# A new order of the steps of all engines, and the first activation table loaded at the start, in a Mamba-2 and feed-forward sandwich

### What is the reference?

```python
# per sequence: x is 512 x 256, D_INNER = 512, D_STATE = 128, 8 heads of 64, 4 taps
def _mamba2(x, ...):
    zxbcdt = x @ in_proj_w.T                       # z 512, xBC 768, dt 8 columns
    xBC = silu(causal_conv4(xBC, conv_w) + conv_b) # -> xs 512, B 128, C 128
    dt = softplus(dt + dt_bias); A = -exp(A_log); dA = exp(dt * A)
    # scan over tokens: S = dA * S + (xs * dt) outer B;  y = S @ C
    y = y + D * xs
    y = y * silu(z)
    y = y * rsqrt(mean(y * y) + 1e-05) * norm_w
    return y @ out_proj_w.T

u  = layernorm(x)
x1 = x + layernorm(u + _mamba2(u, ...))
h  = gelu(layernorm(x1) @ ternary(W1).T + b1)
out = x1 + layernorm(layernorm(x1) + h @ ternary(W2).T + b2)
```

### Which lines change?

The entries of ORDER are the same, one for one, but most stand at other places, so nearly every engine issues its steps in another order. Besides, ScalarE calls `use(EXP_LN)` before its first step; its first step with exp, "a log", then finds the set loaded. Instructions, buffers, transfers and semaphores are else the same. The number of table loads in ScalarE's order is 10 in both. The head and the end of the list:

```diff
--- before.py
+++ after.py
@@ -36,79 +36,79 @@
 ORDER = [
     ("ln1 first", 0), ("ln1 first", 1), ("ln1 pow first", 0), ("ln1 pow first", 1), ("u first", 0), ("u first", 1),
-    ("uT", 0), ("ln1", 1), ("uT hi", 0), ("ln1 pow", 1), ("w hi", 0), ("uT lo", 0), ("u", 1), ("uT", 1), ("a log", 0),
-    ("w hi", 1), ("conv in", 0), ("uT hi", 1), ("w lo", 0), ("w hi", 2), ("uT lo", 1), ("conv in", 1), ("w hi", 3),
-    ("conv in", 2), ("w lo", 1), ("conv in", 3), ("ln1", 2), ("ln1", 3), ("ln1 pow", 2), ("conv in", 4), ("tap0", 0),
-    ("u", 2), ("tap1", 0), ("conv in", 5), ("ln1 pow", 3), ("tap0", 1), ("u", 3), ("uT", 2), ("tap1", 1),
-    ("conv in", 6), ("uT hi", 2), ("wdt hi", 0), ("tap1", 2), ("uT lo", 2), ("wdt lo", 0), ("tap0", 2), ("taps", 0),
-    ("uT", 3), ("tap0", 3), ("dt in", 0), ("wout scale", 0), ("tap1", 3), ("dt copy", 0), ("conv in", 7),
-    ("uT hi", 3), ("w lo", 2), ("wout hi", 0), ("uT lo", 3), ("taps", 1), ("dt in", 1), ("tap1", 4), ("tap0", 4),
-    ("conv in", 8), ("dt copy", 1), ("add tap1", 0), ("abs sum", 0), ("dt", 0), ("dt", 1), ("add tap1", 1), ("z", 0),
-    ("softplus", 0), ("softplus", 1), ("softplus exp", 0), ("add tap1", 2), ("softplus", 2), ("conv in", 9),
-    ("softplus", 3), ("softplus", 4), ("mask", 0), ("softplus", 5), ("z silu", 0), ("softplus", 6), ("softplus", 7),
-    ("silu", 0), ("softplus", 8), ("z", 1), ("softplus", 9), ("tap1", 5), ("softplus", 10), ("softplus", 11),
-    ("tap1", 6), ("softplus", 12), ("softplus", 13), ("add tap1", 3), ("tap0", 5), ("softplus", 14),
-    ("step decay", 0), ("sums", 0), ("z silu", 1), ("dt floor", 0), ("taps", 2), ("wout lo", 0), ("z", 2),
-    ("sum exps", 0), ("log dt", 0), ("conv in", 10), ("b2", 0), ("log dt rows", 0), ("silu", 1), ("dt decay", 0),
-    ("add tap1", 4), ("tap0", 6), ("head sums", 0), ("conv in", 11), ("tap1", 7), ("split sums", 0), ("z silu", 2),
-    ("add tap1", 5), ("tap0", 7), ("z", 3), ("silu", 2), ("chunk decay", 0), ("taps", 3), ("diff rhs", 0),
-    ("tap1", 8), ("head sums", 1), ("tap0", 8), ("diff rhs", 1), ("abs sums", 0), ("z silu", 3), ("silu", 3),
-    ("add tap1", 6), ("z", 4), ("silu", 4), ("split sums", 1), ("silu", 5), ("add tap1", 7), ("diff lhs", 0),
-    ("conv in", 12), ("z silu", 4), ("w1", 0), ("xT", 0), ("diff", 0), ("B and G", 0), ("decay", 0), ("tap0", 9),
-    ("diff", 1), ("z", 5), ("B G copy", 0), ("decay", 1), ("mask G", 0), ("tap1", 9), ("diff", 2), ("x token", 0),
-    ("mix", 0), ("conv in", 13), ("decay", 2), ("x state", 0), ("abs sum", 1), ("taps", 4), ("xT", 1), ("skip", 0),
...
-    ("down", 13), ("hidden hi v", 15), ("residual", 2), ("down", 14), ("hidden lo v", 15), ("residual", 3),
-    ("ffn out", 2), ("down", 15), ("store", 5), ("last stats", 0), ("last mean", 0), ("store", 4), ("last stats", 1),
-    ("last mean", 1), ("last pow", 0), ("last center", 0), ("last pow", 1), ("last center", 1), ("last out", 0),
-    ("last out", 1), ("store", 6), ("store", 7),
+    ("uT", 0), ("ln1", 1), ("uT hi", 0), ("w hi", 0), ("uT lo", 0), ("ln1 pow", 1), ("a log", 0), ("w hi", 1),
+    ("conv in", 0), ("u", 1), ("w lo", 0), ("uT", 1), ("w hi", 2), ("conv in", 1), ("uT hi", 1), ("w lo", 1),
+    ("uT lo", 1), ("conv in", 2), ("wdt hi", 0), ("w hi", 3), ("conv in", 3), ("ln1", 2), ("conv in", 4), ("tap1", 0),
+    ("ln1 pow", 2), ("ln1", 3), ("tap0", 0), ("conv in", 5), ("wdt lo", 0), ("tap1", 1), ("u", 2), ("dt in", 0),
+    ("ln1 pow", 3), ("tap0", 1), ("taps", 0), ("tap0", 2), ("w lo", 2), ("uT", 2), ("conv in", 6), ("tap1", 2),
+    ("uT hi", 2), ("dt copy", 0), ("conv in", 7), ("abs sum", 0), ("mask", 0), ("uT lo", 2), ("u", 3), ("uT", 3),
+    ("tap1", 3), ("conv in", 8), ("uT hi", 3), ("wout scale", 0), ("tap1", 4), ("uT lo", 3), ("tap0", 3), ("taps", 1),
+    ("dt in", 1), ("tap0", 4), ("add tap1", 0), ("dt", 0), ("dt copy", 1), ("tap1", 5), ("add tap1", 1), ("dt", 1),
+    ("z", 0), ("wout hi", 0), ("softplus", 0), ("softplus", 1), ("softplus exp", 0), ("wout lo", 0), ("conv in", 9),
+    ("softplus", 2), ("softplus", 3), ("softplus", 4), ("softplus", 5), ("z silu", 0), ("softplus", 6),
+    ("softplus", 7), ("tap0", 5), ("softplus", 8), ("z", 1), ("add tap1", 2), ("softplus", 9), ("silu", 0),
+    ("softplus", 10), ("softplus", 11), ("silu", 1), ("softplus", 12), ("softplus", 13), ("b2", 0), ("z silu", 1),
+    ("softplus", 14), ("z", 2), ("dt floor", 0), ("step decay", 0), ("taps", 2), ("log dt", 0), ("tap0", 6),
+    ("sums", 0), ("log dt rows", 0), ("sum exps", 0), ("chunk decay", 0), ("head sums", 0), ("add tap1", 3),
+    ("conv in", 10), ("split sums", 0), ("z silu", 2), ("add tap1", 4), ("tap1", 6), ("z", 3), ("silu", 2),
+    ("add tap1", 5), ("dt decay", 0), ("tap1", 7), ("silu", 3), ("head sums", 1), ("diff rhs", 0), ("z silu", 3),
+    ("split sums", 1), ("xT", 0), ("diff lhs", 0), ("z", 4), ("diff rhs", 1), ("x token", 0), ("tap0", 7),
+    ("taps", 3), ("skip", 0), ("abs sums", 0), ("conv in", 11), ("silu", 4), ("silu", 5), ("x state", 0),
+    ("z silu", 4), ("B and G", 0), ("diff", 0), ("add tap1", 6), ("conv in", 12), ("w1", 0), ("decay", 0),
+    ("B G copy", 0), ("diff", 1), ("mask G", 0), ("xT", 1), ("decay", 1), ("x token", 1), ("diff", 2), ("z", 5),
+    ("tap1", 8), ("decay", 2), ("tap0", 8), ("mix", 0), ("state", 0), ("tap1", 9), ("conv in", 13), ("tap0", 9),
...
+    ("down", 13), ("hidden hi v", 15), ("hidden lo v", 15), ("down", 14), ("ffn out", 2), ("residual", 3),
+    ("down", 15), ("store", 5), ("last stats", 0), ("store", 4), ("last mean", 0), ("last pow", 0),
+    ("last center", 0), ("last stats", 1), ("last mean", 1), ("last out", 0), ("last pow", 1), ("last center", 1),
+    ("store", 6), ("last out", 1), ("store", 7),
@@ -1057,6 +1057,8 @@
                     nc.scalar.preload_act_table_set(table)
                     loaded[0] = table
 
+            use(EXP_LN)
+
             def wdt_high(_):
```

More of the change, by code:

```diff
@@ L56 @@
-    ("add tap1", 6), ("z", 4), ("silu", 4), ("split sums", 1), ("silu", 5), ("add tap1", 7), ("diff lhs", 0),
-    ("conv in", 12), ("z silu", 4), ("w1", 0), ("xT", 0), ("diff", 0), ("B and G", 0), ("decay", 0), ("tap0", 9),
-    ("diff", 1), ("z", 5), ("B G copy", 0), ("decay", 1), ("mask G", 0), ("tap1", 9), ("diff", 2), ("x token", 0),
-    ("mix", 0), ("conv in", 13), ("decay", 2), ("x state", 0), ("abs sum", 1), ("taps", 4), ("xT", 1), ("skip", 0),
-    ("state", 0), ("x token", 1), ("intra", 0), ("diff rhs", 2), ("new state", 0), ("skip", 1), ("y", 0), ("diff", 3),
@@ L61 @@
[L61 to L95, removed]
@@ L96 @@
-    ("gate mean", 3), ("ln2 stats", 2), ("gate hi", 7), ("hidden lo", 4), ("gelu", 5), ("project", 6),
-    ("hidden hi", 5), ("gate lo", 7), ("gate pow", 3), ("residual", 0), ("up", 7), ("hidden lo v", 5), ("ln2 pow", 2),
-    ("gelu", 6), ("project", 7), ("ffn out", 0), ("hidden hi", 6), ("store", 1), ("u2", 2), ("store", 0), ("down", 4),
-    ("hidden lo", 6), ("attn out", 3), ("gelu", 7), ("attn stats", 3), ("u2T", 2), ("down", 5), ("u2T hi", 2),
-    ("hidden hi", 7), ("u2T lo", 2), ("attn pow", 3), ("down", 6), ("x1", 3), ("up", 8), ("hidden lo v", 7),
@@ L101 @@
-    ("up", 9), ("ln2 stats", 3), ("gelu", 8), ("down", 7), ("hidden hi", 8), ("ln2 pow", 3), ("gelu", 9), ("up", 10),
-    ("ffn stats", 1), ("u2", 3), ("hidden lo", 8), ("up", 11), ("hidden hi", 9), ("u2T", 3), ("gelu", 10),
-    ("ffn pow", 1), ("hidden lo v", 9), ("down", 8), ("u2T hi", 3), ("gelu", 11), ("u2T lo", 3), ("down", 9),
-    ("hidden hi", 10), ("up", 12), ("residual", 1), ("hidden lo", 10), ("ffn out", 1), ("hidden hi", 11), ("up", 13),
-    ("store", 2), ("hidden lo v", 11), ("store", 3), ("gelu", 12), ("down", 10), ("gelu", 13), ("hidden hi v", 12),
@@ L106 @@
-    ("down", 11), ("hidden hi v", 13), ("hidden lo v", 12), ("up", 14), ("ffn stats", 2), ("up", 15), ("gelu", 14),
-    ("hidden lo v", 13), ("ffn pow", 2), ("down", 12), ("hidden hi v", 14), ("gelu", 15), ("hidden lo v", 14),
-    ("down", 13), ("hidden hi v", 15), ("residual", 2), ("down", 14), ("hidden lo v", 15), ("residual", 3),
-    ("ffn out", 2), ("down", 15), ("store", 5), ("last stats", 0), ("last mean", 0), ("store", 4), ("last stats", 1),
-    ("last mean", 1), ("last pow", 0), ("last center", 0), ("last pow", 1), ("last center", 1), ("last out", 0),
@@ new lines @@
+    ("x state", 1), ("new state", 0), ("abs sum", 1), ("taps", 4), ("skip", 1), ("inter", 1), ("diff rhs", 2),
+    ("diff", 3), ("decay", 3), ("abs sums", 1), ("diff rhs", 3), ("diff lhs", 1), ("inter decay", 1), ("diff", 4),
+    ("tap0", 10), ("w2", 0), ("B and G", 1), ("intra", 0), ("decay", 4), ("B G copy", 1), ("mask G", 1), ("xT", 2),
+    ("B and G", 2), ("conv in", 14), ("z silu", 5), ("x token", 2), ("B G copy", 2), ("z", 6), ("scale state", 1),
+    ("tap0", 11), ("mask G", 2), ("y", 0), ("silu", 6), ("add tap1", 7), ("state", 1), ("gate", 0), ("z silu", 6),
@@ new lines @@
+    ("diff lhs", 2), ("mix", 1), ("xT", 3), ("x state", 2), ("silu", 7), ("z", 7), ("new state", 1), ("taps", 5),
```

(44 more changed lines are left out.)

### What did one profiled run look like?

How to read it: one execution, slowest core, us unless ns; L and a number is a source line. 1 busy time by engine, 2 the same in 40 slices (tenths; PEclk the granted TensorE clock), 3 DMA queues, 4 the chain that set the end, 5 groups by cost and what they waited for, 6 DMA issues and landing times.

```text
span 141.8 us, 2971 instructions; the slowest of 8 cores (140.6 to 141.9 us)
## 1 busy us (share of the span) xinstructions
PE 122.0 (86%) x937; PEld 100.0 (71%) x937; DVE 116.8 (82%) x258; ACT 108.3 (76%) x210; POOL 93.1 (66%) x125
## 2 busy tenths in 40 slices
PE   0329888988978997799998999999999999999970
PEld 0129665756766755575875597679899999999960
DVE  0672589689899999999979999989989969756993
ACT  3086679999999996899983966858972995898471
POOL 7519239999992694179849999386993774543311
PEclk9999999999999999999999999999999999999999
DMA  3699960000000000000000000000000010002012
GB/s 93 153 300 298 312 245 18 0 2 0 7 2 0 0 5 0 0 0 0 5 0 0 2 5 0 2 5 0 0 5 0 0 62 17 2 0 76 0 64 88
DMA packets 3571, 6.27 MB, mean 44 GB/s; under 512 B 610, under 2 KB 2788, under 8 KB 3300
## 3 DMA queue, kind: packets, MB, share of 16 engines
q1 hardware_dynamic: 3556, 6.08, 14.0%
HBM read 5.03 MB, written 1.05 MB: 43 GB/s over the span
## 4 chain that ended last, share of the span: by engine, by line
PE 42%; ACT 22%; DVE 13%; issue 8%; DMA 7%; SPq 3%; POOL 2%; DVEq 1%; POOLq 0%; ACTq 0%
PE pZ L1447 8%; DMA X<-x 7%; PE pC L1469 6%; PE pT L1271 5%; PE pY L1421 5%; PE pG L1409 3%; SPq L494 3%; PE pE L1430 3%; PE pE L1377 3%; ACT L1057 3%; DVE acc L782 3%; PE pC L1508 3%; ACT xbc L1118 2%; ACT xbc L1112 2%; PE pZ L1343 2%
## 5 line engine op out<-in xcount | busy, mean ns | idle before, releaser
L1250 ACT ACTIVATE w_f<-pC,colp 128x256 f32<-128x256 f32 x32 | 13.4, 471 | 5.1 <-PE pC L1469 4.2
L782 DVE SCALAR_TENSOR_TENSOR acc<-pC,colp,acc 128x510 f32<-128x510 f32 (+2 forms) x24 | 16.3, 738 | 0.0
L1469 PE MATMUL pC<-wz_hi,w_t 128*128 128x256 f32 x64 | 16.2, 290 | 0.0
L1469 PE MATMUL pC<-wz_lo,w_t 128*128 128x256 f32 x64 | 15.7, 282 | 0.0
L1057 ACT ACT_TABLE_LOAD x10 | 12.8, 1283 | 0.2
L616 POOL TENSOR_TENSOR acc<-acc,xbc 128x511 f32<-128x511 f32 x10 | 12.9, 1310 | 0.0
L1469 PEld LDWEIGHTS pC<-wz_hi,w_t 128*128 128x128 f32 x64 | 12.2, 191 | 0.1
L1168 ACT ACTIVATE R<-pE 128x512 f32<-128x512 f32 x16 | 9.7, 603 | 3.4 <-PE pE L1377 3.3
L1469 PEld LDWEIGHTS pC<-wz_lo,w_t 128*128 128x128 f32 x64 | 12.2, 191 | 0.0
L1308 PE MATMUL pC<-uTh,wx_hi 128*128 128x512 f32 (+1 forms) x28 | 11.3, 407 | 0.6 <-DVE acc L782 0.5
L1271 PE MATMUL pT<-ident,u 128*128 128x128 f32 x16 | 3.8, 360 | 9.4 <-DVE u L748 5.7
(11 more groups left out here) (213 smaller groups left out, 442.9 us busy)
## 6 DMA issues: line engine op xcount, KB each, us to landing
w_f<-w SPq DMA_DIRECT2D x2, 1024.0 KB, 13.5
out<-acc SPq DMA_DIRECT2D x8, 128.0 KB, 1.9
X<-x SPq DMA_DIRECT2D x3, 256.0 KB, 8.8
wz_f<-w_z SPq DMA_DIRECT2D x1, 512.0 KB, 8.1
wout_f<-w_out SPq DMA_DIRECT2D x1, 512.0 KB, 13.1
wx_f<-w_x SPq DMA_DIRECT2D x1, 384.0 KB, 7.2
X<-x SPq DMA_DIRECT2D x2, 128.0 KB, 2.7
wx_f<-w_x SPq DMA_DIRECT2D x1, 256.0 KB, 6.4
```

Source lines behind the costliest of these rows:

```text
L782: nc.vector.scalar_tensor_tensor(acc[q % RING][:, tap:L], conv_bank(q)[:, 0:L - tap], colp[:, w:w + 1], acc[q % RING][:, tap:L], ALU.mult, ...
L1250: nc.scalar.activation(hf[q % 2][:, c, :], pF[q % 2][:, c * HALF:(c + 1) * HALF], ACT.Gelu, bias=colp[:, m:m + 1]).then_inc(gelu_ready, 1)
L1469: last = nc.tensor.matmul(pF[q % 2][:, c2 * HALF:(c2 + 1) * HALF], w1_t[:, c, m * P:(m + 1) * P], part[n % 2][:, c, :], start=(c, k) == (0 ...
```

### How fast was the old version?

| | before |
|---|---|
| time, median of 3 runs | 143.1 us (143.06 to 143.43) |
| profiled execution: its time, span of the slowest core | 143.65 us, 141.8 us |
| spans of the 8 cores | 140.6 to 141.9 us |
| busy: TensorE, VectorE, ScalarE, GpSimd | 122.0 (86%), 116.8 (82%), 108.3 (76%), 93.1 us (66%) |
| table loads on ScalarE at line 1057 | 10, of 1.283 us each, 12.8 us in all |
| chain that ended last | PE 42%, ACT 22%, DVE 13%, issue 8%, DMA 7% |

### Faster or slower?

New time over old: 0.9922, so faster.

| | before | after |
|---|---|---|
| time, median of 20 runs each | 143.67 us | 142.44 us |
| ratio to before | | 0.9922 (95% interval 0.9901 to 0.9942) |
| profiled execution: time, span of the slowest core | 143.65, 141.8 us | 143.29, 141.6 us |
| spans of the 8 cores | 140.6 to 141.9 us | 138.5 to 141.6 us |
| busy: TensorE, VectorE, ScalarE, GpSimd | 122.0, 116.8, 108.3, 93.1 us | 122.2, 117.4, 108.0, 95.2 us |

The change made the kernel 0.8% faster, about 1.1 us. (The 143.1 us of before in the forecast is the median of three earlier runs.) Ratios are of fast runs alone (a program on all cores has a second, slower state), and the one profiled execution of the kernel with the new order only until softplus was a slow run, 147.54 us against a median of 145.97 us, so its rows are read for single steps only. Before and after are compared on core 6, which was the slowest of before.

What follows compares the result with a forecast made beforehand. ScalarE is full from about 28 us, TensorE later (100 to 110 us), so gains come only before and at the very end. 143.1 - 1.3 + 0.3 gives about 142.1 us, range 139.8 to 144.0 us.

Steps and rivals of the forecast that it cites:

- The early load: First exp table load, 1.28 us at 7.92 us, moved to the start: weight casts behind it up to 1.3 us earlier.
- The convolution was to start sooner: First convolution half is issued before the second set of transposes.
- the first full group: First full convolution group expected some 0.7 us sooner.
- The gaps of ScalarE ahead of 23 us: Idle of 1.05, 1.70 and 0.30 us near pair 2's "uT hi"; with the load, 1.0 to 1.5 us gained.
- The sum over W1: 1.91 us step, now ahead of "uT hi" of pair 3; may wait some 0.6 us for its weight.
- New waits of 0.3 us: Between 45 and 60 us: a loss of about 0.3 us, set against the gain handed to TensorE's full part.
- The tail: At the very end: order on VectorE nearly unchanged, so no gain.
- the slower side: W1 sum waits long, delaying pair 3's split; softplus and decays about 1.5 us later, 144.3 us; chance of slower 0.22.

### Why was the prediction right in its time and wrong in what makes it?

The forecast was 142.1 us, 0.7% faster. Measured was 0.8% faster (142.44 against 143.67 us, ratio 0.9922, 0.9901 to 0.9942). That the time came so close is in part luck: one part that was to gain gave nothing, one was counted too high by a factor of two, and one that was to cost gained.

**The main cause is the new order, taken as a whole.** With the old position of the table load and the new order the kernel took 141.44 us, ratio 0.9887. With the load at the start and the old order it took 143.65 us, ratio 1.0039. TensorE is what ends last, its busy time hardly changes (122.0 and 122.2 us), and the order removes waits: from 6 us on, its gaps above 0.12 us sum to 9.3 us before, 7.3 us after, and 7.0 us with the order alone (median of the cores; 10.5, 8.5 and 6.9 us on core 6).

**The early load was expected to be a gain and is none.** This was the step of the prediction that failed. Under the old order it is a loss (0.4%, clear of noise); under the new one the kernel with it measured 0.9922 and the one without it 0.9887, a loss by the medians, but with intervals that overlap. The load, 1.28 us, did leave the path between the casts, and the second cast of the weight came earlier, but by 0.6 us (9.1 against 9.7 us, median of the cores), as a wait for a transfer stands in the load's place. With the order alone it came at 9.2 us. And the same delay had kept GpSimd's remainder of the projection weight ("w lo 0", which waits for the cast) behind VectorE's normalisation of tile pair 1 ("u 1"). Where pair 1 lands late, the two now meet. Core 3 after, VectorE:

```profile
7.95 0.75 DVE L727 BATCH_NORM_STATS2 st<-X 128x6 f32<-128x256 f32 x2 [1.76 <-DMA X<-x]
...
10.04 2.24 DVE L759 TENSOR_SCALAR u<-X,mv,rs 128x256 f32<-128x256 f32 x2 [0.22 <-POOL rs L579]
```

GpSimd on the same core:

```profile
10.17 3.79 POOL L596 TENSOR_TENSOR wx_lo<-wx_f,wx_hi 128x768 fp32r<-128x768 f32 x2 [0.16 <-ACT wx_hi L1074]
```

A core where they do not meet, core 4 of the same execution, VectorE and then GpSimd:

```profile
8.22 0.73 DVE L759 TENSOR_SCALAR u<-X,mv,rs 128x256 f32<-128x256 f32 x2
```

```profile
9.37 3.62 POOL L596 TENSOR_TENSOR wx_lo<-wx_f,wx_hi 128x768 fp32r<-128x768 f32 x2 [1.18 <-ACT wx_hi L1074]
```

"u 1" takes 0.73 us alone and 2.24 us when "w lo 0" starts 0.13 us behind it. Everything after it on that core is later: TensorE waits 0.8 us more between the transposes of pair 1, and makes its matmuls of 256 columns one every 0.21 us until 16.3 us, where on core 6 they come every 0.12 us from 13.7 us on (granted clock 1.00 in both). Core 3 ended at 141.6 us while the median core ended at 139.8. A part of this lateness is that of the input: its pair 1 landed last, and "u 1" began 0.8 us later than on the next core. As the time is that of the slowest of eight cores, a meeting on one core is enough. In the profiled executions of the two kernels with the load at the start and the new order only up to softplus or up to decay 7, 5 of 16 cores had it, at 2.2 to 3.9 us, and in each of the two the core with the 3.8 us ended last (145.8 and 142.0 us). In those without the early load (before, the order alone, and the old order until softplus with the new one behind) none of 24 cores had it. The worst core, core 7 with the new order until softplus, VectorE and then GpSimd:

```profile
9.19 3.81 DVE L759 TENSOR_SCALAR u<-X,mv,rs 128x256 f32<-128x256 f32 x2 [0.22 <-POOL rs L579]
```

```profile
9.20 3.66 POOL L596 TENSOR_TENSOR wx_lo<-wx_f,wx_hi 128x768 fp32r<-128x768 f32 x2
```

The Trainium skill, page "SBUF — State Buffer", section "SBUF: two separate sides", says that VectorE and GpSimd share one port pair under an exclusive lock that is held for the whole instruction, against VectorE's instructions in a 2-port mode or with two SBUF inputs. The trace agrees: on core 3 the first of the two normalisations, begun before GpSimd, took 0.41 us as always, and the second, begun at 10.37 us beside a GpSimd instruction that ran from 10.17 to 12.12 us, ended at 12.28 us, as if it stood still until that instruction ended. In the worst core, beside both GpSimd instructions, the step grew by 3.1 us.

All of this is shown for the cores that end late. How much of the time it makes is less sure: the order alone had 0.9857 to 0.9917 and the whole change 0.9901 to 0.9942. The slowest core ended 1.1 us after the median core with the whole change, and 0.45 us after it with the order alone (0.8 us in before; medians of the runs). With the whole change and a wait that holds "w lo 0" until "u 1" is done, the ratio was 0.9882 (0.9833 to 0.9931), at the value of the order alone, but with an interval that overlaps that of the whole change; its slowest core ended 0.65 us after the median core. The meeting is also not the only thing that sets cores apart: the kernel with the old order until softplus and the new one behind it has no early load, no core of its profiled execution had the meeting, and still 10 of its 96 core spans ended over 1.2 us after the median core. And with the load alone under the old order, the profiled execution had no such meeting on any core, took 143.02 us, less than the median of 143.65, and so does not show what made that kernel 0.4% slower. That part is not settled.

**The convolution was to start sooner, with the first full group some 0.7 us sooner.** The first half: yes, the first convolution matmul came at 8.5 us instead of 10.2 (median of the cores). It is the order that does it: it came at 8.3 us with the order alone, and at 9.7 us with the early load alone. The full group: no. ScalarE's first use of it is at 14.3 us in both. The second transposes now wait behind a half group at TensorE's slow start (a matmul of 256 columns every 0.21 us there, every 0.12 us later, at a granted clock of 1.00 in both), and "uT hi" of pair 1, ScalarE's rounding of those transposes, went from 10.6 to 10.9 us.

**The gaps of ScalarE ahead of 23 us were to be filled, with 1.0 to 1.5 us gained when it becomes full.** The gap of 1.70 us was filled, but the gain was 0.6 us: the exp of softplus came at 26.2 us instead of 26.8 (median of the cores). Sized too high by a factor of two.

**The sum over W1, moved ahead, was to wait perhaps 0.6 us for its weight.** It did not wait on any core. It started at 19.36 us on core 6, right behind the step before it.

**New waits of 0.3 us were expected between 45 and 60 us.** The sign was wrong, and here lies the other half of the gain: TensorE's lead over before grew from 1.1 to 2.9 us between 52 and 60 us. On core 6 two waits account for most of it: "inter decay" of tile 1, VectorE's scaling of a product with the state, came 3.9 us sooner (51.34 against 55.20 us) and the wait for it fell from 1.0 to 0.3 us, and a wait of 0.8 us at 58.9 us for ScalarE's decay matrices is gone from there. Of this lead 1.0 us was lost again between 60 and 70 us.

**The tail was to stay as it was.** Right: from TensorE's last matmul to the end of the core it was 4.3 us in both (137.64 to 141.9, and 135.88 to 140.2 us).

So a gain from ahead of 28 us that was counted too large, a loss between 45 and 60 us that was a gain, and a cost of the early load that was not seen, together gave nearly the time forecast. Of the slower side I had named a long wait for W1. What bore out as the danger was another: with the early load and the new order up to the exp of softplus only, the kernel took 145.97 us (ratio 1.0189), with the new order only behind it and no early load 145.04 us (1.0089). Neither part gives the gain without the other. Both have a meeting of VectorE and GpSimd that the whole order has not: the split of b2 (the second bias of the feed-forward part) on VectorE, 1.0 us where GpSimd is idle beside it, takes 3.1 us on all cores of the first and 2.4 to 3.0 us on all cores of the second. From the exp of softplus to the first mix, the step of VectorE that multiplies the decay matrices, 21.4 us pass in the first and 22.1 us in the second, against 20.2 us in before and in the whole change (median of the cores). That these meetings make all of the loss is not shown, as no run keeps them apart. With the early load and the new order up to decay 7 (about 64 us) the median core gained 1.1 us of the 1.4 us that it gained with the new order alone, so most of the moves that gain stand ahead of that. Which single moves they are was not taken apart further than this.

### What carries over to other kernels?

- An order for in-order engines is one piece. Half of a better order was worse than the old one, by 1.9% and 0.9%, so judge it whole and do not expect an early lead to last: 1.8 us at 23 us were 0.7 us at 34 us, where another engine was full.
- Before a delay is taken away, look at what it kept apart. Here 1.28 us of a table load held a GpSimd step away from a VectorE step, and the whole change measured 0.8% faster where the order alone measured 1.1% (with intervals that overlap).
- When an order is changed, compare the durations of the same VectorE step before and after. A step that grew (1.0 to 3.1 us here) points at a GpSimd step that now runs beside it.
- When the metric is the slowest core, look at the spread of the cores beside the median core: with the early load and the new order up to decay 7 the median core was 1.1 us faster and the time was not clear of that of before (ratio 0.9981, 0.9952 to 1.0010).

### What did the runs show of the hardware?

- A VectorE tensor_scalar pair on SBUF operands of 0.73 us took 2.23 to 3.85 us where GpSimd tensor_tensors (128x768, 1.8 us each) ran at its side. Casts of one row of 256 took 2.66 instead of 0.61 us, the mix (128x1024) 2.12 instead of 1.23 us.
- It goes the other way too: where VectorE's step had begun first, GpSimd's first instruction took 1.93 to 1.95 us instead of 1.82.
- A table load on ScalarE at 0.79 us was there in all kernels. Without a load written ahead of the first step it stood at the line of the first cast (1091 in before) and another came before "a log". With one written at the start there was only that: 210 and 209 instructions on ScalarE, 11 and 10 table loads. So the early load takes the place of one that was there anyway, and the second is gone.
- The cores of one execution differ by when their inputs land: the statistics of tile pair 1 began between 5.8 and 8.0 us on the eight cores after. This decides which core meets the GpSimd step.
